# Graph network, last four node halves: both scatters in a half's own step, one-hots on GpSimd, scaling on VectorE

### Which function is being tuned?

```python
edge_in = concatenate([edges, nodes[receivers], nodes[senders]], axis=-1)
h = relu(edge_in @ We1 + be1)
new_edges = h @ We2 + be2
agg = segment_sum(new_edges, receivers, num_segments=N_NODES)
node_in = concatenate([agg, nodes], axis=-1)
new_nodes = relu(node_in @ Wn1 + bn1) @ Wn2 + bn2
out = layernorm(nodes + new_nodes, axis=-1)
```

### What does the change do?

In a half without edges in its own step, both scatters (`add_messages` with `w` 0 and 1) and both relus are issued in that step, one after the other. The one-hots of the four halves 94 to 97 are made by GpSimd after its gathers, block by block in eight operations, once VectorE has made the offsets `in_block` (semaphore `placed`); VectorE makes the offsets alone there. `scale_half` of ScalarE is gone: VectorE multiplies by the reciprocal deviation in these halves as it does in all others.

```diff
--- before.py
+++ after.py
@@ -624,6 +624,11 @@
 
                 with pool.Fori(2, EPAIRS) as i:
                     gather(i)
+                for h in range(2 * EPAIRS - LAG, NPAIRS):
+                    pool.wait_ge(placed, h + 3)
+                    for k in range(BLOCKS):
+                        oh = pool.tensor_scalar(onehot[:, h % 2, k, :], place[:, :], in_block[:, h % 2, k:k + 1], None, ALU.is_equal)
+                    oh.then_inc(onehot_made, 1)
 
             def general_path():
                 pool.wait_ge(gathered[1], U * 16)
@@ -859,7 +864,7 @@
                         if nodes_too:
                             pe.wait_ge(x_in[s], 32 * (i - 1))
                             turn_x(h, s, first)
-                        if has_half(i, s, -1):
+                        if has_half(i, s, -1) and has_edges(i + s - 1):
                             add_messages(h - 1, 1 - s, 1)
                         if edges_too and s == 0:
                             hide_edges(i, s)
@@ -874,6 +879,8 @@
                             pe.wait_ge(windows_in[s], 16 * BLOCKS * (i - 1))
                             pe.wait_ge(onehot_made, h + 1)
                             add_messages(h, s, 0)
+                        if nodes_too and not edges_too:
+                            add_messages(h, s, 1)
                         if turned_ahead(i + s, 1 - s):
                             if 2 * i + s == 3:
                                 stay_warm(ps_new, 20)
@@ -1035,16 +1042,6 @@
                 else:
                     act.wait_ge(n_normed, h + 1)
                     act.dma_start(rows_of_half(out, h), res[:, 2 * slot:2 * slot + 2, :]).then_inc(res_out[slot], 16)
-
-            def scale_half(h, slot):
-                act.wait_ge(n_centered, h + 1)
-                act.wait_ge(n_rstd, h + 1)
-                for w in range(2):
-                    for u in range(U):
-                        row = res[:, 2 * slot + w, u * D:(u + 1) * D]
-                        part = act.activation(row, row, ACT.Copy, scale=rstd[:, 2 * u + w:2 * u + w + 1])
-                    if w == 1 or is_last(h):
-                        part.then_inc(n_normed, 1)
 
             def root_nodes(h, first):
                 act.wait_ge(n_aggr, h + 1)
@@ -1136,10 +1133,10 @@
                             halve_receivers(i)
                         if has_half(i, s, 2):
                             load_x(h + 2, s, nodes_too)
-                        if has_half(i, s, -2) and not edges_too:
-                            scale_half(h - 2, s)
                         if nodes_too:
                             relu_nodes(h, 0, first)
+                        if nodes_too and not edges_too:
+                            relu_nodes(h, 1, first)
                         if has_half(i, s, -2):
                             store_half(h - 2, s)
                         if edges_too:
@@ -1362,7 +1359,7 @@
                     ag = dve.bn_aggr(meanvar[:, u, :], stats[:, u, :])
                 ag.then_inc(n_aggr, 1)
 
-            def norm_nodes(h, slot, use, scaled=True):
+            def norm_nodes(h, slot, use):
                 result = res[:, 2 * slot:2 * slot + 2, :].rearrange("p w (u d) -> p u w d", u=U)
                 if not is_first(use):
                     dve.wait_ge(res_out[slot], 16 * use)
@@ -1371,11 +1368,7 @@
                                   meanvar[:, :, 0].rearrange("p (u w) -> p u w", u=U).unsqueeze(3)
                                   .to_broadcast([P, U, 2, D]), ALU.subtract).then_inc(n_centered, 1)
                 dve.wait_ge(n_std, h + 1)
-                if not scaled:
-                    dve.wait_ge(n_normed, h)
                 dve.reciprocal(rstd[:, :], std[:, :]).then_inc(n_rstd, 1)
-                if not scaled:
-                    return
                 dve.wait_ge(n_centered, h + 1)
                 dve.wait_ge(n_rstd, h + 1)
 
@@ -1386,7 +1379,7 @@
                                       .to_broadcast([P, U, v - w, D]), ALU.mult).then_inc(n_normed, 1)
 
             def fast():
-                def make_onehots(h, slot, use, by_block):
+                def make_onehots(h, slot, use, by_block, alone):
 
                     dve.wait_ge(windows_in[slot], 16 * BLOCKS * (use + 1))
                     dve.wait_ge(base_moved, h + 1)
@@ -1397,6 +1390,8 @@
                     dve.wait_ge(placed, h + 3)
                     dve.tensor_scalar(half_base[:, :], half_base[:, :], float(HALF), None, ALU.add)\
                        .then_inc(base_moved, 1)
+                    if not alone:
+                        return
                     if by_block:
                         for k in range(BLOCKS):
                             oh = dve.tensor_scalar(onehot[:, slot, k, :], place[:, :], in_block[:, slot, k:k + 1], None,
@@ -1415,9 +1410,9 @@
                         if has_half(i, s, -2):
                             node_stats(h - 2, half_is(i, s, 2))
                         if has_half(i, s):
-                            make_onehots(h, s, i - 2, s == 1 and has_edges(i))
+                            make_onehots(h, s, i - 2, s == 1, has_edges(i))
                         if has_half(i, s, -2):
-                            norm_nodes(h - 2, s, i - 3, has_edges(i))
+                            norm_nodes(h - 2, s, i - 3)
                         if has_half(i, s, -1):
                             sum_nodes(h - 1, 1 - s, half_is(i, s, 1))
                         if s == 0 and has_edges(i) and not is_first(i):
```

### Where does the old version spend its time?

How to read it: one execution, slowest core, us unless ns; L and a number is a source line. 1 busy time by engine, 2 the same in 40 slices (tenths; PEclk the granted TensorE clock), 3 DMA queues, 4 the chain that set the end, 5 groups by cost and what they waited for, 6 DMA issues and landing times.

```text
span 886.7 us, 31125 instructions
## 1 busy us (share of the span) xinstructions
PE 858.3 (97%) x8293; PEld 763.1 (86%) x8293; DVE 728.7 (82%) x3043; ACT 436.9 (49%) x936; POOL 648.6 (73%) x604
## 2 busy tenths in 40 slices
PE   6799999999999999999999999999999999999985
PEld 6678889898898898988989889889898898988974
DVE  7338888888888888888888888888888888888875
ACT  1334554554545555455455454555545545545455
POOL 6777777777777777777777777777777777777400
PEclk9699999999999999999999999999999999999998
DMA  4488889998899998988989898898899999988862
GB/s 99 107 205 214 217 225 234 225 226 223 233 212 230 235 216 229 234 217 223 232 226 227 221 235 221 219 235 214 231 233 217 226 233 223 229 222 234 207 163 63
DMA packets 384846, 188.79 MB, mean 213 GB/s; under 512 B 186393, under 2 KB 368898, under 8 KB 384817
## 3 DMA queue, kind: packets, MB, share of 16 engines
q1 hardware_dynamic: 150333, 78.72, 37.8%
q10 hardware_dynamic: 215668, 90.44, 37.0%
q0 software_dynamic: 18816, 19.31, 10.0%
HBM read 136.58 MB, written 51.75 MB: 212 GB/s over the span
## 4 chain that ended last, share of the span: by engine, by line
PE 94%; DVE 2%; issue 1%; ACT 1%; ACTq 0%; DMA 0%; SPq 0%; DVEq 0%
PE ps_nh L831 21%; PE ps_msg L805 11%; PE ps_nh L797 11%; PE ps_msg L778 10%; PE ps_s L729 7%; PE ps_eh L746 5%; PE ps_new L814 5%; PE ps_node L787 5%; PE ps_eh L766 3%; PE ps_er L738 3%; PE ps_er L708 3%; PE ps_eh L760 2%; PE ps_s L760 2%; PE ps_eh L748 1%; PE ps_eh L747 1%
## 5 line engine op out<-in xcount | busy, mean ns | idle before, releaser
L604 POOL DMA_INDIRECT sender<-in_x,gather_ids x196 | 247.9, 1265 | 59.8 <-issue 59.8
L600 POOL DMA_INDIRECT edge_recv<-in_x,gather_ids x196 | 198.2, 1011 | 64.7 <-issue 59.1
L609 POOL DMA_INDIRECT edge_recv<-in_x,gather_ids x196 | 200.5, 1023 | 59.7 <-issue 58.5
L1028 ACT ACTIVATE nhid<-ps_nh,bn_c 128x512 f32<-128x512 f32 x196 | 135.3, 690 | 174.7 <-PE ps_nh L831 127.7
L831 PE MATMUL ps_nh<-onehot,windows 128*128 128x128 f32 x1568 | 217.2, 282 | 0.0
L831 PEld LDWEIGHTS ps_nh<-onehot,windows 128*128 128x128 f32 x1568 | 190.1, 192 | 16.7 <-issue 16.6
L1349 DVE SCALAR_TENSOR_TENSOR sum_t<-ps_msg,bn_c,node_t 128x512 f32<-128x512 f32 x98 | 73.6, 751 | 66.0 <-PE ps_msg L805 65.9
L1355 DVE BATCH_NORM_STATS2 stats<-ps_new 128x6 f32<-128x64 f32 x784 | 112.2, 216 | 3.8 <-PE ps_new L814 3.8
L797 PEld LDWEIGHTS ps_nh<-node_t,wn_xx 64*128 64x128 f32 x1568 | 95.5, 188 | 22.6 <-issue 19.2
L797 PE MATMUL ps_nh<-node_t,wn_xx 64*128 64x128 f32 x1568 | 109.1, 279 | 4.8 <-ACT nhid L1028 4.8
L778 PE MATMUL ps_msg<-we2n,ehid 128*128 128x128 f32 x784 | 107.6, 281 | 0.7 <-ACT ehid L993 0.7
(11 more groups left out here) (135 smaller groups left out, 1336.7 us busy)
## 6 DMA issues: line engine op xcount, KB each, us to landing
windows<-messages SPq DMA_DIRECT2D x784, 65.0 KB
messages<-rec ACTq DMA_DIRECT2D x97, 260.0 KB
xt<-in_x ACTq DMA_DIRECT2D x195, 128.0 KB
out<-res ACTq DMA_DIRECT2D x97, 256.0 KB
xwin<-in_x SPq DMA_DIRECT2D x196, 96.0 KB
edge_recv<-in_edge_attr ACTq DMA_DIRECT2D x97, 128.0 KB
edge_recv<-in_x,gather_ids POOLq DMA_INDIRECT x392
rel_b<-rels SPq DMA_DIRECT2D x49, 128.0 KB
```

The costliest lines, as they stand in the source:

```text
L600: pool.indirect_dma_start(out=edge_recv[:, s, u, D:2 * D], out_offset=None, in_=x, in_offset=bass.IndirectOffsetOnAxis(ap=gather_ids[:, s, ...
L604: pool.indirect_dma_start(out=sender[:, s, u * D:(u + 1) * D], out_offset=None, in_=x, in_offset=bass.IndirectOffsetOnAxis(ap=gather_ids[: ...
L609: pool.indirect_dma_start(out=edge_recv[:, s, u, D:2 * D], out_offset=None, in_=x, in_offset=bass.IndirectOffsetOnAxis(ap=gather_ids[:, s, ...
L1028: act.activation(nhid[:, w, :], ps_nh2[w][:, :], ACT.Relu, bias=bn1_c[:, 0:1]).then_inc(n_relu, 1)
```

### How long did it take before?

| | |
|---|---|
| time before | 891.23 us, median of 3 runs (889.62 to 891.47) |
| profiled execution | 888.42 us, span of the trace 886.7 us |
| mean granted TensorE clock | 0.987 of full speed |
| busy share of the span | PE 97%, VectorE 82%, GpSimd 73%, ScalarE 49% |
| chain that ended last | PE 94%, VectorE 2%, issue 1%, ScalarE 1% |
| first matmul of the first scatter of half 94, 95, 96, 97 | 853.41, 860.70, 866.61, 872.52 us |
| last matmul work of the trace | the transposes that begin at 877.82 us |

### What happened to the run time?

Run time went up by 2.3%.

The changed kernel takes 910.24 us (median of 6 runs, 907.05 to 911.33), the kernel before 889.39 us: ratio 1.0226, 95% interval 1.0204 to 1.0247, so 20.85 us slower. The profiled execution after has a span of 909.3 us.

What follows compares the result with a forecast made beforehand. TensorE was taken to lead the chain of waits in the last four halves; 4 x 0.9 us a half, plus 1.2 us of delays, minus 2 us saved, gave +2.8 us: 894.0 us, 8 in 10 between 890.0 and 899.5.

Steps and rivals of the forecast that it cites:

- That loop: Last four halves: one-hots, both scatters, then transposes back in a row, about 6.8 us a half, 0.9 us more, four times.
- the price of a GpSimd block: One-hots of the last four halves: eight GpSimd operations at a select's 0.28 us, 2.0 to 2.3 us instead of 1.22.
- both scatters at 2.0 us: Last four halves: the two scatters together take 2.0 us, after the one-hots and ahead of the transpose back.
- The possible conflict of VectorE's multiply with GpSimd: Last four halves: VectorE's multiply of 0.69 us may hold GpSimd up; it also delays the last sum by 0.6 us.
- The savings on ScalarE: Dropping ScalarE's scaling of 2.02 us, which once held up a relu, gives about 2 us back.
- 1.2 us at the end: At the kernel's end, two VectorE multiplies worth about 0.7 us replace ScalarE's scaling, saving 1.2 us.
- TensorE's own loop of 5.9 us: Last four halves: the second relu's wait goes, the node copy is exposed about as long, so TensorE's loop stays near 5.9 us.

### Why the change made the kernel slower, and where the prediction went wrong

I had forecast 894.0 us, 2.8 us slower; measured were 910.24 us against 889.39 us, 20.85 us slower. The direction was right, the size wrong by a factor of seven.

**The main cause: the one-hots moved to an engine that needs 4.97 us for them instead of 1.22 us, inside the loop that sets the end.** In a half without edges the transposes back free VectorE's statistics, these the offsets, these the one-hots, and these both scatters and the next transposes back. With the one-hots given back to VectorE and the rest of the change left in, the kernel took 889.78 us, the time before (ratio 0.9994, 0.9980 to 1.0009). With GpSimd's one-hots alone in the old order it took 898.73 us, 8.2 us more than before. So the new order and scaling, which cost nothing measurable with VectorE's one-hots, cost some 12 us more on top of GpSimd's: in the old order one scatter of 0.96 to 1.51 us stands between the one-hots and the transposes back, in the new one both, 3.04 to 3.54 us.

**That loop was foreseen.** The chain of waits of the changed kernel goes through it: GpSimd's eight blocks 4.98 us, both scatters 3.75, transposes back 0.87, statistics and offsets 2.1. I had summed it as 2.1 us of statistics and offsets, 2.2 of GpSimd, 2.0 of scatters and 0.4 of transposes, with handovers 6.8 us a half; after, a half takes 11.3 to 11.9 us.

**The step that failed: the price of a GpSimd block.** I took it from a select on a 128x128 tile, 0.28 us, so 2.0 to 2.3 us for eight blocks. The compare with a scalar for each partition, on the same shape, takes 0.60 us (median), and eight take 4.97 us. That is 2.8 us a half more than assumed, by estimate 11 us for the four halves. The Trainium skill, page GPSIMD Engine Reference, section Engine selection, sends elementwise work to VectorE, with GpSimd about 2 times slower for operations of two inputs and near line rate for one input. Here, with one tensor and one scalar a partition, eight blocks took 4.65 to 4.97 us on GpSimd against 1.65 us block by block on VectorE in a half with edges, about 3 times as long; the measurement decides.

**The step that was missing: what the wait does to TensorE's clock.** I had counted both scatters at 2.0 us, as before. After a wait of 3.2 to 4.0 us in which TensorE did nothing they took 3.04 to 3.54 us, at a granted clock of 0.50 to 0.59 instead of 1.00, mostly the lower of its two levels, 1.2 of 2.4 GHz. Filling the wait with 14 added matmuls a half, whose results nobody reads, held the clock at 1.00 and the scatters at 1.89 us, and the kernel took 903.8 us: 6.4 us less than the changed kernel. Not every wait lowered the clock: with GpSimd's one-hots in the old order TensorE waited 1.34 to 2.94 us, and the clock fell after two of the four waits, those of 2.56 and 1.92 us, and not after the longest. The Trainium skill, page TensorE: Matmul & The Clock Gate, section What's actually happening, has the array throttled to half its clock by default, with activity releasing it; this trace agrees, with its 0.50 to 0.59 after idling. Forecast 2.8, GpSimd's price 11 and the clock 6.4 add up to 20.2 us, an estimate, close to the measured 20.85. The runs themselves go from 889.78 us (VectorE's one-hots, the rest as changed) to 903.8 (GpSimd's, the wait filled) and 910.24 (as changed): 14.0 us for GpSimd's one-hots in place of VectorE's, 6.4 for the clock.

**The possible conflict of VectorE's multiply with GpSimd was right in kind.** I had said that the multiply of 0.69 us may hold GpSimd up. With the multiply on VectorE eight blocks take 4.97 us, with it on ScalarE 4.65 us: 0.32 us a half, 1.3 us in all. The longest single block, one that begins during the multiply, takes 0.93 us; with the multiply on ScalarE the longest takes 0.63 us. The Trainium skill, page SBUF — State Buffer, section Who interferes with whom, states that a VectorE instruction with two inputs in SBUF contends with a GpSimd instruction that reads SBUF; the multiply reads both its inputs from there, and the trace agrees.

**The savings on ScalarE were smaller than forecast, and what there was of them was given back.** I had taken off about 2 us for ScalarE's scaling, which once held up a relu: with VectorE's one-hots and the rest changed, the stretch where it had, from the first scatter of half 94 to that of half 95, fell from 7.29 to 6.03 us, so 1.26 us. I had also named 1.2 us at the end, but left them out of the sum, which with them would have been +1.6 us. The time from the start of the last reciprocal to the end of the last scaling did fall from 2.3 to 1.05 us. But from there to the end of the span it then took 4.5 us, not 2.9, and the whole stretch from the last transposes back to the end stayed, 8.88 us before and 8.95 us in that run; why its last part grew, no run shows. So leaving the 1.2 us out did the forecast no harm, by luck.

I had also let TensorE's own loop of 5.9 us stand as the limit. With the multiply moved onto it VectorE becomes the limit in that run: statistics, one-hots, norm, multiply and sum stand in a row before the transposes back, and a half takes 6.27 us, 0.36 us more than before. The largest loss there is behind the last half: from its first scatter to the last transposes back it took 7.17 us, not 5.30, since both scatters now stand ahead of the transposes back that begin the rest, and the last sum waits behind one more multiply. Order and scaling together thus came to nothing measurable even without GpSimd.

### What carries over to other kernels?

An idle engine is a place for work only if the work is off the path, or if that engine's price for this very operation is known: another operation on a tile of the same size, at half the price, misled here by an estimated 11 us. When a step of a loop gets longer than another engine's slack, price that engine's idle wait too: here TensorE paid for it again, with scatters at 0.50 to 0.59 of the full clock, 6.4 us in all. And before moving an operation to the engine "with time left", add up what that engine does in a row between the two events that close the loop: with VectorE's one-hots the multiply of 0.69 us was enough to make VectorE the limit.

### What did the hardware show that I had not expected?

- GpSimd's compare of a 128x128 fp32 tile with a scalar for each partition takes 0.60 us (0.59 to 0.63 us over the 32 of the run with no multiply beside them), against 0.28 us for its select and 0.28 us (median) for VectorE's own compare of that shape.
- Matmuls added on an otherwise idle TensorE paid for themselves: 14 a half took 6.4 us off the kernel; 24 a half, which outlasted the wait by 1.6 us or more, left it at 909.98 us.
